# A decoder layer's second half: quantised rows transposed by DMA transfers in place of TensorE

**Profiler page.** How to read it: one execution, slowest core, us unless ns; L and a number is a source line. 1 busy time by engine, 2 the same in 40 slices (tenths; PEclk the granted TensorE clock), 3 DMA queues, 4 the chain that set the end, 5 groups by cost and what they waited for, 6 DMA issues and landing times. The chain is left out here.

```text
span 560.8 us, 9511 instructions
## 1 busy us (share of the span) xinstructions
PE 533.3 (95%) x2716; PEld 432.1 (77%) x2716; DVE 435.7 (78%) x1124; ACT 256.7 (46%) x616; POOL 380.9 (68%) x489
## 2 busy tenths in 40 slices
PE   4799999999999999999999989999999999999963
PEld 3688888888878888888887668888888888888841
DVE  5877777776777587777766578999999998999881
ACT  5221222222245122222221344777777777777793
POOL 1566666666366456666565445599999999999677
PEclk9999999999999999999999989999999999999995
DMA  6610101106001001101110011222222222222112
GB/s 233 222 39 19 39 19 39 39 19 229 19 20 37 20 24 34 39 19 39 23 36 0 0 39 41 55 77 77 75 77 77 77 76 77 77 75 77 59 55 94
DMA packets 19597, 33.50 MB, mean 60 GB/s; under 512 B 3513, under 2 KB 3897, under 8 KB 19547
## 3 DMA queue, kind: packets, MB, share of 16 engines
q1 hardware_dynamic: 19547, 32.91, 18.3%
HBM read 24.51 MB, written 8.39 MB: 59 GB/s over the span
## 5 line engine op out<-in xcount | busy, mean ns | idle before, releaser
L988 PE MATMUL bank<-wkh,R 128*128 128x512 f32 x384 | 132.5, 407 | 2.4 <-DVE R L644 1.4
L988 PE MATMUL bank<-wqh,R 128*128 128x512 f32 x384 | 132.7, 407 | 0.0
L988 PE MATMUL bank<-R 128*128 128x512 f32 (+1 forms) x480 | 122.1, 395 | 2.8 <-DVE R L644 2.8
L988 PEld LDWEIGHTS bank<-R 128*128 128x128 f32 (+1 forms) x480 | 89.8, 188 | 24.2 <-DVE R L644 3.4
L309 POOL TENSOR_TENSOR F<-F 128x256 f32<-128x256 f32 x64 | 58.7, 917 | 51.7 <-DVE F L669 51.5
L988 PEld LDWEIGHTS bank<-wkh,R 128*128 128x128 f32 x384 | 73.8, 192 | 20.0 <-DVE R L644 1.8
L988 PEld LDWEIGHTS bank<-wqh,R 128*128 128x128 f32 x384 | 72.4, 189 | 15.2
L668 DVE TENSOR_TENSOR F<-bank,rope_s 128x512 f32<-128x512 f32 x64 | 44.1, 688 | 51.4 <-PE bank L988 51.4
L300 POOL TENSOR_TENSOR st<-st,consts 128x1 f32<-128x1 f32 x96 | 18.6, 194 | 87.3 <-DVE st L660 87.2
L988 PE MATMUL bank<-wkl,R 128*128 128x512 f32 x192 | 77.1, 402 | 0.0
L988 PE MATMUL bank<-wql,R 128*128 128x512 f32 x192 | 75.6, 394 | 0.0
(11 more groups left out here) (107 smaller groups left out, 999.9 us busy)
## 6 DMA issues: line engine op xcount, KB each, us to landing
xin<-in_x SPq DMA_DIRECT2D x64, 256.0 KB, 2.7
out<-yo SPq DMA_DIRECT2D x32, 256.0 KB, 2.0
q_x<-in_wk SPq DMA_DIRECT2D x4, 256.0 KB, 4.1
q_x<-in_wq SPq DMA_DIRECT2D x4, 256.0 KB, 5.7
q_x<-in_rhs_T SPq DMA_DIRECT2D x1, 1024.0 KB, 5.6
q_x<-in_wa_T SPq DMA_DIRECT2D x1, 1024.0 KB, 8.0
wv_s<-in_wv SPq DMA_DIRECT2D x1, 1024.0 KB, 5.5
wo_s<-in_wo SPq DMA_DIRECT2D x1, 1024.0 KB, 7.4
```

Source lines behind the costliest of these rows:

```text
L988: last = pe.matmul(ps, a(c), m(c), start=opens and c == 0 and k == 0, stop=closes and c == n - 1 and k == 2)
```

**Starting point.**

| | before |
|---|---|
| median of 3 runs | 561.69 us (561.23 to 562.79) |
| the profiled execution | 562.74 us, span 560.8 us |
| granted TensorE clock, mean | 0.986 of full speed |
| busy: TensorE (matmuls) | 533.3 us, 95% |
| busy: VectorE | 435.7 us, 78% |
| busy: GpSimd | 380.9 us, 68% |
| busy: ScalarE | 256.7 us, 46% |
| transfers: load of a tile, store of a tile | 256 KB each, 2.7 us and 2.0 us from issue to landing |

**Reference program.**

```python
x = x + linear_attention(layernorm(x))                 # first half; x is (2, 2048, 512) float32
x = x + local_cross_attention(ctx, layernorm(x))       # windows of 4 over 77 context rows
x = x + _L0_ffn_ref(layernorm(x), rhs)

def _L0_ffn_ref(lhs, rhs):                             # rhs is (512, 512)
    lhs_scale = absmax(lhs, axis=2) / 127              # one scale a row
    rhs_scale = absmax(rhs, axis=0) / 127
    q_lhs = clip(round(lhs / lhs_scale), -127, 127).astype(int8)
    q_rhs = clip(round(rhs / rhs_scale), -127, 127).astype(int8)
    acc = dot(q_lhs, q_rhs)                            # int32
    return acc.astype(float32) * lhs_scale * rhs_scale
```

**Modification.** A new function `integers` on ScalarE subtracts 1.5 x 2^23 from the rounded tile and writes it as bf16 (`nq`). `integer_transposes` goes from TensorE to SyncE: four transposing transfers of 128 x 128 bf16 bring each tile from `nq` to `nT`. TensorE's transposes and ScalarE's eviction `integers_out` are gone. `last_product` waits for the transfers; it, `row_scale`, `column_scales` and `output` run at lag 7 (`output` 8 in GpSimd's count, which starts a step earlier) in place of 6. The order of the functions in the steps of every engine is new.

```diff
--- before.py
+++ after.py
@@ -118,11 +118,12 @@
 
         c3, u3_0, y8, y9 = (wv_s[:, n, :] for n in range(4))
         u3 = (u3_0, wo_s[:, 0, :])
-
-        low = [u.bitcast(BF16).rearrange("p (n e) -> p n e", e=2)[:, :, 0] for u in u3]
+        nT_in = [sem("nT_in0"), sem("nT_in1")]
+
         cvh, cvl = R[0:CW, 2], R[0:CW, 3]
         aTh, aTl = (R[0:CW, 4, n, 0:2 * P].rearrange("p (s n) -> p s n", s=2) for n in range(2))
         nT = wo_s[:, 1, :].bitcast(BF16).rearrange("p (s n) -> p s n", s=2)
+        nq = wo_s[:, 3, :].bitcast(BF16).rearrange("p (s n) -> p s n", s=2)
         sco = small[:, :, 272:272 + CW]
         esc = small[:, :, 356:356 + CW]
         att = sb("att", [P, 2, CW], F32)
@@ -164,7 +165,7 @@
             P3_done cT_set P4_done hid_set z_set tz_set p_set n1_set s_set mx_set nb_set
             e_set sq_set g_set rs_set a_set P5_done aTh_set aTl_set P6_done cvh_set cvl_set x2_set
             bn3_done stats3 eps3 rstd3 norm3_set normed3
-            amax_set sc_set inv_set u_set P7_done nT_set P8_done y8_set y9_set out_set""".split()
+            amax_set sc_set inv_set u_set nq_set P8_done y8_set y9_set out_set""".split()
         s = {n: sem(n) for n in names}
 
         def some(count):
@@ -267,17 +268,27 @@
                     sp.wait_ge(s["x1_set"], t - 1)
                 load_x(t, t % 2, xin, xb_in)
 
+            def integer_transposes(t):
+                sp.wait_ge(s["nq_set"], t + 1)
+                if t >= 2:
+                    sp.wait_ge(s["P8_done"], t - 1)
+                for c in range(DC):
+                    sp.dma_start(nT[:, t % 2, c * P:(c + 1) * P], nq[:, t % 2, c * P:(c + 1) * P],
+                                 transpose=True).then_inc(nT_in[t % 2], 16)
+
             def store(t):
                 sp.wait_ge(s["out_set"], t + 1)
                 sp.dma_start(out_t[t], yo[:, t % 2, :]).then_inc(stored[t % 2], 16)
 
             def b_step(i):
-                if has(i, 7):
-                    store(i - 7)
-                if has(i, -2):
-                    load_b(i + 2)
-
-            run(a_step, lambda: None, b_step, -2, 7)
+                if has(i, -7):
+                    load_b(i + 7)
+                if has(i, 3):
+                    store(i - 3)
+                if has(i, -1):
+                    integer_transposes(i + 1)
+
+            run(a_step, lambda: None, b_step, -7, 3)
             for n in range(2):
                 sp.wait_ge(stored[n], 16 * (NT // 2))
 
@@ -364,19 +375,19 @@
                 pool.tensor_tensor(yo[:, t % 2, :], q_x[:, t, :], y9, ALU.add).then_inc(s["out_set"], 1)
 
             def b_step(i):
-                if has(i, -3):
-                    head_products(i + 3)
+                if has(i, -4):
+                    head_products(i + 4)
+                if has(i, 8):
+                    output(i - 8)
                 if has(i, 3):
                     norm_scale(3, i - 3, 0, "y8_set", i - 3 - 3)
                 if has(i, 0):
                     norm_scale(2, i, 0, "e_set", i - 3)
-                if has(i, 6):
-                    column_scales(i - 6)
                 if has(i, -3):
                     normalise_q(i + 3)
-                if has(i, 6):
-                    output(i - 6)
-            run(a_step, middle, b_step, -3, 6)
+                if has(i, 7):
+                    column_scales(i - 7)
+            run(a_step, middle, b_step, -4, 8)
 
 
         @block.scalar
@@ -580,15 +591,15 @@
 
                 act.wait_ge(s["inv_set"], t + 1)
                 if t >= 2:
-                    act.wait_ge(s["P7_done"], t - 1)
+                    act.wait_ge(s["nq_set"], t - 1)
                 act.activation(u3[t % 2], c3, ACT.Copy, scale=sm_[:, t % 4, 11:12], bias=ROUND).then_inc(s["u_set"], 1)
 
-            def integers_out(t):
-
-                act.wait_ge(s["P7_done"], t + 1)
-                if t >= 2:
-                    act.wait_ge(s["P8_done"], t - 1)
-                act.activation(nT[:, t % 2, :], psN[:, 0:D // 2].bitcast(I16), ACT.Copy).then_inc(s["nT_set"], 1)
+            def integers(t):
+
+                act.wait_ge(s["u_set"], t + 1)
+                if t >= 2:
+                    act.wait_ge(nT_in[t % 2], 64 * (t // 2))
+                act.activation(nq[:, t % 2, :], u3[t % 2], ACT.Copy, bias=-ROUND).then_inc(s["nq_set"], 1)
 
             def row_scale(t):
 
@@ -603,39 +614,39 @@
                         m_hi(1, c, psY[c])
                 if has(i, 2):
                     distances(i - 2)
+                if has(i, 5):
+                    quantise(i - 5)
+                if has(i, 2):
+                    exponent(i - 2)
+                if has(i, 2):
+                    gauss(i - 2)
+                if has(i, 4):
+                    last_norm(i - 4)
+                if has(i, 1):
+                    hidden(i - 1)
                 if has(i, 1):
                     score_scale(i - 1)
-                if has(i, 2):
-                    gauss(i - 2)
-                if has(i, 2):
-                    exponent(i - 2)
                 if has(i, 5):
-                    quantise(i - 5)
-                if has(i, 1):
-                    hidden(i - 1)
-                if has(i, 4):
-                    last_norm(i - 4)
+                    integers(i - 5)
                 if has(i, -2):
                     qT_hi(i + 2)
-                if has(i, 0):
-                    x1T_out(i)
                 if has(i, 1):
                     half_tanh(i - 1)
                 if has(i, 2):
                     attT_out(i - 2)
                 if has(i, 1):
                     position(i - 1)
-                if has(i, 6):
-                    row_scale(i - 6)
-                if has(i, 5):
-                    integers_out(i - 5)
+                if has(i, 7):
+                    row_scale(i - 7)
+                if has(i, 0):
+                    x1T_out(i)
                 if i == -2:
                     ksum_out(1, psQ)
                     act.wait_ge(w_in["cn"], 16)
                     for n in range(B):
                         split_hi(cvh[:, n, :], cv[:, n, :], "cvh_set")
 
-            run(a_step, middle, b_step, -2, 6)
+            run(a_step, middle, b_step, -2, 7)
 
 
         @block.vector
@@ -923,18 +934,20 @@
             def b_step(i):
                 if has(i, 2):
                     above_window(i - 2)
-                if has(i, -2) and i > -2:
-                    inverse_denominators(i + 2)
+                if has(i, 5):
+                    quant_scale(i - 5)
+                if has(i, -3) and i > -3:
+                    denominators(i + 3)
                 if has(i, 2):
                     below_window(i - 2)
-                if has(i, 5):
-                    quant_scale(i - 5)
-                if has(i, 2):
-                    best_score(i - 2)
                 if has(i, 5):
                     inverse_scale(i - 5)
                 if has(i, 4):
                     norm_bias(3, i - 4, 0)
+                if has(i, 2):
+                    best_score(i - 2)
+                if has(i, -3) and i > -3:
+                    inverse_denominators(i + 3)
                 if has(i, 2):
                     exponent_bias(i - 2)
                 if has(i, 0):
@@ -951,18 +964,16 @@
                     statistics(3, i - 3, "x2_set")
                 if has(i, 1):
                     hidden_sum(i - 1)
+                if has(i, 4):
+                    row_maximum(i - 4)
                 if has(i, 3):
                     mean_variance(3, i - 3, "normed3")
                 if has(i, 0):
                     mean_variance(2, i, "e_set")
-                if has(i, 4):
-                    row_maximum(i - 4)
-                if has(i, -3) and i > -3:
-                    denominators(i + 3)
+                if has(i, -2):
+                    qT_lo(i + 2)
                 if has(i, 2):
                     attT_lo(i - 2)
-                if has(i, -2):
-                    qT_lo(i + 2)
                 if i == -2:
                     kv_mask(1)
                 if i == 0:
@@ -1197,21 +1208,9 @@
                 product(psW[:, :], lambda _: aTh[:, t % 2, :], lambda _: aTl[:, t % 2, :],
                         lambda _: cvh[:, n, :], lambda _: cvl[:, n, :], 1).then_inc(s["P6_done"], 1)
 
-            def integer_transposes(t):
-
-                pe.wait_ge(s["u_set"], t + 1)
-                if t >= 1:
-                    pe.wait_ge(s["nT_set"], t)
-                else:
-                    pe.wait_ge(s["ml_set"], B * DC)
-                for c in range(DC):
-                    last = pe.transpose(psN[:, c * P // 2:(c + 1) * P // 2].bitcast(BF16),
-                                        low[t % 2][:, c * P:(c + 1) * P], id_b[:, :])
-                last.then_inc(s["P7_done"], 1)
-
             def last_product(t):
 
-                pe.wait_ge(s["nT_set"], t + 1)
+                pe.wait_ge(nT_in[t % 2], 64 * (t // 2 + 1))
                 if t >= 1:
```

(6 more changed lines are left out.)

**After the run.** Slower: a run takes 1.4% more time than it did.

| | before | after |
|---|---|---|
| median | 562.24 us (561.23 to 562.89, 4 runs) | 569.49 us (569.27 to 571.58, 4 runs) |
| ratio to before | | 1.0139, 95% interval 1.0118 to 1.016 |
| span of the profiled execution | 560.8 us | 567.4 us |
| busy: TensorE (matmuls) | 533.3 us | 526.8 us |
| granted TensorE clock, mean | 0.986 | 0.971 |

The change makes the kernel 1.4% slower, though TensorE, which bounds the steady part, has 6.5 us less to do. Three things happened, one after the other in time, and the last has the opposite sign of the first two: the way into the second half got shorter, the steady part got faster, and the emptying of the pipeline at the end got slower.

What follows compares the result with a forecast made beforehand. The prediction took TensorE to bound the second half: 561.7 us less 6 us for the removed transposes plus 2.5 us given back at the end made 558.2, taken as 558 us, with a range of 553 to 568.

Steps and rivals of the forecast that it cites:

- TensorE is the bound of the steady part: Second half: TensorE busy all 70.00 of 70 us; dropping four transposes saves 0.22 us a tile, at most 7.0, counted 6.
- The landing is hidden in the steady part: Second half: transfers have over a 6.84 us step before the product reads them, unless with load and store they occupy the queue longer.
- The end gives back 2 us: After the last context product: the last tile's four transfers cost 2 us more in landing, the extra lag step up to 1.
- the 2.5 counted: Loss at the end, in us, as entered in the sum 561.7 - 6 + 2.5 = 558.2 us.
- Of orders and lag the sum counts only up to 1 us of loss at the end: End of the kernel: one step of extra lag adds up to 1 us; the sum has no term for the new orders.
- The strongest way to the other side: Transfers over 1.7 us each set the queue's pace or delay loads and stores; 7.2 us a tile, about 573 us; slower: 0.25.

**Why the prediction was wrong.**

What sets the measured outcome is the issue of the transposing transfers while the pipeline empties (the drain: from the start of the last context product to the end). Each of the four a tile holds SyncE's queue for 1.23 us, so the queue passes a tile every 5.64 us in the drain, where the engines passed one about every 3.2 us before. The drain grew from 17.3 to 32.5 us. With two of the four transfers of each tile left out the kernel took 558.7 us, with the same half of the bytes moved by four smaller transfers 569.8 us, and with the last six tiles transposed on TensorE 558.2 us, against 569.5 us with the change as it is and 562.2 us before it. So what costs is the number of transfers, not their bytes, and their landing and the new orders add little.

- *TensorE is the bound of the steady part, and the four transposes cost it 0.22 us a tile, 7.0 us in all, of which I counted 6:* right. The tile went from 6.84 to 6.60 us. From the first context product to the last it takes 195.44 us with the transfers and 200.78 us with the same orders and TensorE's transposes, 5.3 us less. VectorE and GpSimd, at 65.98 and 65.38 us of 70, didn't bind. The 0.39 us of the group's own time would have given 12.5 us for 32 tiles; the distance from its start to the next group's start was the right row.
- *The landing is hidden in the steady part, unless the transfers with load and store hold the queue for longer than a step:* right. The queue's list takes 6.18 us of the 6.60. It is close. VectorE once waited 0.76 us for a load, at 436.04 us; this load was issued at 431.39, just ahead of four transposing transfers whose issue ran to 6.00 us in place of 4.95. What made it late isn't shown, and the step of TensorE around it still took 6.59 us (432.43 to 439.02).
- *The end gives back 2 us for the landing of the last tile's transfers and up to 1 us for the step of lag:* this is the step that failed. It priced the drain by the latency of one tile. The drain has several tiles in it, and their pace is set by the slowest server: five products are still to come after the start of the last context product, and the queue that feeds them needs 5.64 us for each. Measured were 15.1 us more in place of the 2.5 counted. With all tiles transposed on TensorE again, under the new orders and the lag of seven, the drain took 20.1 us: 2.8 us of the 15.1 come with lag and orders, and the other 12.3 us with the transfers.
- *Of orders and lag the sum counts only up to 1 us of loss at the end:* they also gained. From the end of the first half to the first context product it takes 22.96 us in place of 26.22, and 22.95 us with all tiles transposed on TensorE under the same orders and lag: 3.3 us that the prediction didn't count. By luck this gain made the miss smaller.
- *The strongest way to the other side: over 1.7 us a transfer, so that the queue sets the pace of the steady part, about 573 us:* the right resource, tested against the wrong stage. A transfer took 1.23 us, under that bound, and the queue still decided, since the bound that matters in the drain is that of a drain step: (3.2 - 0.68) / 4 = 0.6 us a transfer, with 3.2 us for the distance of two products in the drain before, and 0.68 us for the store's issue and the gap behind it.

The Trainium skill, "VectorE: DVE Perf Modes", section "The three transpose paths", gives 1309 ns for a 128 x 128 bf16 transpose by DMA and 390 ns on TensorE. The trace has 1.23 us of issue and 2.4 us to landing for the transfer, and for TensorE four such transposes in 0.39 us, which held the engine for 0.22 us; so by what each holds its engine or queue for, the gap measured here is wider than the page's. The Trainium skill, "DMA: Bandwidth & Descriptors", section "Rules for kernel authors", says of small transfers that "under 64 KB you're paying mostly overhead". The trace agrees for these transfers of 32 KB (128 x 128 of 2 bytes): with half the bytes the issue of each took the same 1.23 us, and the landing the same 2.4 us.

**What to carry to other kernels.**

When work moves to a queue, compare the queue's time a tile with the shortest step that any stage has, the filling and emptying of the pipeline included, and not only with the steady step that hides it. What the drain cost here was the pace of its slowest server times the tiles left in the pipeline, not the latency of the last one. Work can be moved for the steady tiles alone: with the last six tiles left on TensorE the same idea was a gain of 0.7%. And a change that also reorders the pipeline needs a run of the reordering alone: here the order and the lag gained 3.3 us ahead of the first context product and gave back 2.8 us in the drain, which the total of 563.2 against 562.6 us doesn't show.

**What the runs showed of the hardware.**

- The issue of a transposing transfer occupies SyncE's queue for 1.23 us (median of 128) whether it moves 128 or 64 rows of 128 elements of 2 bytes. The issue of a plain transfer of 256 KB occupies it for 0.43 to 0.58 us beside them, and for 0.34 to 0.43 us in the steady part of the kernel before.
- Single issues took up to 2.89 us. What lengthened them isn't shown.
- The queue, not the DMA engines, was full: between 540 and 558 us the engines were busy for 0.23 of the time.
- The pauses of TensorE in the drain went with a lower granted clock: with 5.44 us of matmuls in the 18 us from 540 to 558 us it was 0.50, the lower of its two levels (1.2 GHz against 2.4), where it was 0.74 with 9.40 us of matmuls in the same stretch before. A product of four matmuls took 1.89 us at it, against 1.03 us in the steady part. The last product, behind which nothing hides it, took 1.89 us in the kernel before too.
